# Keys spread by a 0/1 mask, token rows loaded ahead of the slot weights, the last output projections among the experts

**Profile.** How to read it: one execution, slowest core, us unless ns; L and a number is a source line. 1 busy time by engine, 2 the same in 40 slices (tenths; PEclk the granted TensorE clock), 3 DMA queues, 4 the chain that set the end, 5 groups by cost and what they waited for, 6 DMA issues and landing times.

```text
span 312.6 us, 8198 instructions
## 1 busy us (share of the span) xinstructions
PE 253.1 (81%) x3225; PEld 212.4 (68%) x3225; DVE 170.5 (55%) x434; ACT 81.4 (26%) x179; POOL 154.3 (49%) x171
## 2 busy tenths in 40 slices
PE   0399768995989986967989999999999999998000
PEld 0259334654478776856879989999999999997000
DVE  7993874452335687762364445454544454544094
ACT  4533523221222001100323243242333333341000
POOL 4837527777777777200035446463464635545300
PEclk9999998998699999997899999999999999999655
DMA  5995688969798878586967677786877879761398
GB/s 179 412 374 102 137 172 186 225 161 205 180 218 222 192 198 220 163 276 161 93 172 258 222 247 251 257 254 215 274 239 247 264 231 289 224 200 44 127 380 323
DMA packets 90197, 68.76 MB, mean 220 GB/s; under 512 B 65216, under 2 KB 74944, under 8 KB 90160
## 3 DMA queue, kind: packets, MB, share of 16 engines
q1 hardware_dynamic: 75648, 54.88, 62.6%
q0 software_dynamic: 4320, 9.15, 8.3%
q10 hardware_dynamic: 10192, 4.21, 5.6%
HBM read 43.61 MB, written 24.61 MB: 218 GB/s over the span
## 4 chain that ended last, share of the span: by engine, by line
PE 59%; DMA 13%; DVE 9%; SPq 6%; ACTq 5%; issue 4%; ACT 2%; POOL 1%; POOLq 0%; DVEq 0%
PE ps L989 19%; PE ps L998 19%; PE ps L875 5%; PE ps L860 5%; PE ps L893 4%; ACTq L484 4%; DMA vb<-ybuf 3%; DMA o_heads<-on 3%; DMA stage<-slots 3%; PE ps L849 2%; PE ps L979 2%; DMA qkv<-stage 2%; SPq L286 2%; DMA vb<-qkv 1%; ACT stage L461 1%
## 5 line engine op out<-in xcount | busy, mean ns | idle before, releaser
L441 POOL DMA_INDIRECT ybuf<-ex,dst_of x71 | 68.0, 957 | 96.4 <-DVE ex L815 82.3
L417 POOL DMA_INDIRECT slots<-xrow,slot x64 | 61.6, 963 | 24.7 <-issue 19.2
L989 PE MATMUL ps<-dif,wb 128*128 128x256 f32 (+1 forms) x320 | 70.6, 364 | 1.8 <-DVE xrow L787 1.2
L998 PE MATMUL ps<-wb,xrow 128*128 128x128 f32 x568 | 69.8, 275 | 0.0
L998 PEld LDWEIGHTS ps<-wb,xrow 128*128 128x128 f32 x568 | 66.6, 192 | 0.7
L989 PEld LDWEIGHTS ps<-dif,wb 128*128 128x128 f32 x320 | 54.5, 194 | 8.4 <-issue 2.1
L556 ACT ACTIVATE xrow<-ps,wb 128x256 f32<-128x256 f32 (+1 forms) x80 | 31.7, 447 | 83.6 <-PE ps L989 83.6
L787 DVE TENSOR_SCALAR xrow<-ps,wb 128x256 f32<-128x256 f32 (+1 forms) x80 | 32.6, 450 | 32.1 <-PE ps L989 32.1
L893 PE MATMUL ps<-vb,etz 128*32 128x72 f32 x1024 | 34.2, 302 | 5.4 <-DVE etz L739 2.8
L893 PEld LDWEIGHTS ps<-vb,etz 128*32 128x32 f32 x1024 | 31.8, 127 | 9.7 <-DVE etz L739 6.9
L875 PE MATMUL ps<-qk 64*32 64x128 f32 x1024 | 32.7, 394 | 4.5 <-ACT stage L464 3.1
(11 more groups left out here) (124 smaller groups left out, 196.4 us busy)
## 6 DMA issues: line engine op xcount, KB each, us to landing
wb<-in_wpack SPq DMA_DIRECT2D x40, 578.0 KB, 4.2
slots<-xg SPq DMA_DIRECT2D x1, 4795.0 KB, 20.6
qkv<-stage SPq DMA_DIRECT2D x17, 256.0 KB
qk<-qkv SPq DMA_DIRECT2D x64, 64.0 KB
vb<-ybuf SPq DMA_DIRECT2D x8, 512.0 KB, 6.8
xg<-slots SPq DMA_DIRECT2D x31, 128.0 KB, 4.2
xt<-in_x SPq DMA_DIRECT2D x4, 512.0 KB, 6.8
vb<-qkv ACTq DMA_DIRECT2D x64, 32.0 KB
```

The costliest lines, as they stand in the source:

```text
L417: pool.indirect_dma_start(out=slots, out_offset=bass.IndirectOffsetOnAxis(ap=slot[:, k, t:t + 1], axis=0), in_=xrow[:, t, :], in_offset=No ...
L441: pool.indirect_dma_start(out=ybuf, out_offset=bass.IndirectOffsetOnAxis(ap=dst_of[:, at + n:at + n + 1], axis=0), in_=ys[:, u % RING, n, ...
L989: mm(p_h[j][:, 0:n], wb[:, r, w1_at + j * P:w1_at + (j + 1) * P], xgT[:, r, 0:n], start=True, stop=True).then_inc(h_mm, 1)
L998: last = mm(p_y[u % 2][:, n * DM:(n + 1) * DM], hT[:, r, j, n * P:(n + 1) * P], wb[:, r, w2_at + j * DM:w2_at + (j + 1) * DM], start=(j == ...
```

**Starting point.**

| | before |
|---|---|
| median of 3 runs | 313.13 us (311.5 to 313.42) |
| profiled execution: its time, its span | 314.31 us, 312.6 us |
| PE busy | 253.1 us (81%) |
| DVE busy | 170.5 us (55%) |
| POOL busy | 154.3 us (49%) |
| ACT busy | 81.4 us (26%) |
| `qk<-qkv` transfers on SP | 64 |
| `vb<-qkv` transfers on ACT | 64 |
| POOL indirect transfers to `slots`, to `ybuf` | 64, 71 |

**Computes.**

```python
xn = _layernorm(x, axis=-1)
x = x + _L0_attn_ref(xn, ...) + _L0_ffn_ref(xn, ...)
# attention: b=4, s=1024, h=16, hd=8
scores = jnp.einsum('bshd,bstd->bsht', Q, K) / math.sqrt(hd)
attn = jax.nn.softmax(scores, axis=-1)
out = jnp.einsum('bsht,bstd->bshd', attn, V).reshape(b, s, dm) @ Wfc.T
# experts: E=8, top 2
gate_scores = softmax(x @ Wg + bg)
h = relu(x @ W1[e] + b1[e]); expert_out = h @ W2[e] + b2[e]
out = sum over the two best experts of expert_out * softmax(their gate scores)
```

**Change tried.**

- Keys of a chunk are loaded whole into a dense tile (two transfers for queries and keys in place of eight). They are then multiplied by a 0/1 mask into the 8 positions: 5 on ACT and 3 on DVE (chunk 0: all on DVE, ahead of the gate's arithmetic; chunk 1: 2 and 6). The dense tile shares memory with the zeros that fill `slots`, and later with the ring of slot rows `xg`.
- Four of each chunk's eight value transfers go from ACT to SP; values have a semaphore of their own. Projections of chunk 1 are issued among the token transposes.
- SP loads the first four tiles of slot rows and `metas` before it writes and gathers the attention of chunk 6. DVE computes `slot_weights` after the second tile's hidden layer, not the first's.
- Single-block tiles are tiles 11, 15, ..., 35, 38 and 39, in place of 3, 7, ..., 35. The output projection of chunk 6 comes in the step of tile 2, that of chunk 7 in the step of tile 4; that of chunk 5 before the last value product.
- POOL adds sets 3 and 6 of the expert rows at the end; DVE adds the other six.

```diff
+SINGLES = [*range(11, NU - 1, 4), NU - 2, NU - 1]
+ON_ACT, ON_ACT_FIRST = 5, 2
+ON_POOL = (3, 6)
...
-                at_least(sp, scores, 2 * (m - 1))
-                sp.wait_ge(written[m % STAGES], 48 * (m // STAGES + 1))
-                qk_v = qkv[m, 0:2].rearrange("k (j p x) -> j p k x", j=NJ, p=P // NJ)
-                for j in some:
-                    sp.dma_start(qk[j:P:NJ, b, 1:4 + j:2 + j].rearrange("p k h g -> p k (h g)"), qk_v[j]).then_inc(qk_loaded[b], 16)
+                at_least(sp, scores, 2 * (m - 1))
+                at_least(sp, spread_a, m - 2)
+                at_least(sp, spread_v, m - 1)
+                sp.wait_ge(written[m % STAGES], 32 * (m // STAGES + 1))
+                for k, to in ((0, qk[:, b, 1]), (1, keys[:, b])):
+                    sp.dma_start(to.rearrange("p h g -> p (h g)"), qkv[m, k].rearrange("(p x) -> p x", p=P)).then_inc(qk_loaded[b], 16)
...
             write_heads_of(0)
+            sp.wait_ge(filled, 32)
             sp.wait_ge(qk_zero[0], 1)
             load_queries_and_keys(0)
...
             for u in range(RING):
                 load_weights(u)
-            write_outputs(NC - 2)
-            gather_outputs(NC - 2)
+            sp.wait_ge(spread_a, NC - 1)
+            sp.wait_ge(spread_v, NC)
             sp.wait_ge(routed, 16 * TOP * NT)
             load_slots(0)
             load_slots(1)
             sp.dma_start(metas, slots_v[:, :, DM:ROW]).then_inc(metas_in, 16)
             load_slots(2)
             load_slots(3)
+            write_outputs(NC - 2)
+            gather_outputs(NC - 2)
             write_outputs(NC - 1)
             gather_outputs(NC - 1)
...
+            def spread_keys(m, some):            # ACT
+                b = m % 2
+                act.wait_ge(mask_ready, 2)
+                act.wait_ge(qk_loaded[b], 32 * (m // 2 + 1))
+                for j in some:
+                    last = nc.scalar.activation(qk[:, b, 3 + j], keys[:, b], ACT.Copy, scale=mask[:, j:j + 1])
+                last.then_inc(spread_a, 1)
...
+            def spread_keys(m, some):            # DVE
+                b = m % 2
+                dve.wait_ge(qk_loaded[b], 32 * (m // 2 + 1))
+                for j in some:
+                    last = v.tensor_scalar(qk[:, b, 3 + j], keys[:, b], mask[:, j:j + 1], None, ALU.mult)
+                last.then_inc(spread_v, 1)
+
+            dve.wait_ge(mask_ready, 2)
+            spread_keys(0, range(NJ))
             a, rs, second = (gm[:, k, :] for k in range(3))
...
             hidden(0)
-            slot_weights()
-            dve.wait_ge(dst_ready, 1)
-            add_attention(NC - 2)
             for u in range(1, NU):
                 hidden(u)
+                if u == 1:
+                    slot_weights()
+                    dve.wait_ge(dst_ready, 1)
                 outputs(u - 1)
-                if u == 3:
+                if u == 2:
+                    add_attention(NC - 2)
+                if u == 4:
                     add_attention(NC - 1)
```

More of the change, by code:

```diff
@@ L85, in build @@
         mod_e = sb("mod_e", [P, E])
+        mask_of = sb("mask_of", [P, 2, NJ])
+        mask = sb("mask", [P, NJ])
         tiles_of = sb("tiles_of", [P, 2, E])
@@ L124, in build @@
         zeros = xg[:].rearrange("p r n c -> p (r n c)")
+        keys = zeros.rearrange("p (b h g) -> p b h g", b=2, g=NG)
         scratch = wb[:].rearrange("p r n -> p (r n)")
@@ L184, in build @@
         mod_ready = sem("mod_ready")
+        mask_ready = sem("mask_ready")
         carry_ready = sem("carry_ready")
@@ L196, in build @@
         qk_loaded = sems("qk_loaded", 2)
+        spread_a = sem("spread_a")
+        spread_v = sem("spread_v")
+        v_written = sems("v_written", STAGES)
         v_loaded = sems("v_loaded", 2)
@@ L227, in build @@
         y_half = sem("y_half")
-        y_added = sem("y_added")
+        y_half_pool = sem("y_half_pool")
+        y_added = sems("y_added", SETS)
         stored = sem("stored")
@@ L235, in blocks @@
         def blocks(u):
-            if u % RING == RING - 1 and u // RING < SINGLE_TILES:
-                return PAIR_BLOCKS + u // RING, 1
-            return SH * (u - min(u // RING, SINGLE_TILES)), SH
+            if u in SINGLES:
+                return PAIR_BLOCKS + SINGLES.index(u), 1
+            return SH * (u - sum(w < u for w in SINGLES)), SH
         def blocks_out(u):
@@ L273, in write_head, with load_queries_and_keys, load_values @@
                     sp.dma_start(qkv[m, k].rearrange("(b p x) -> p b x", b=REGIONS, p=P),
-                                 stage[:, slot_, k, :].rearrange("p (b x) -> p b x", b=REGIONS)).then_inc(written[slot_], 16)
+                                 stage[:, slot_, k, :].rearrange("p (b x) -> p b x", b=REGIONS)).then_inc(v_written[slot_], 16)
             def write_heads_of(m):
-                for k in range(3 if m == 0 else 2):
+                for k in range(2):
                     write_head(m, k)
-            def load_queries_and_keys(m, some=range(NJ)):
+            def load_queries_and_keys(m):
                 b = m % 2
                 at_least(sp, scores, 2 * (m - 1))
-                sp.wait_ge(written[m % STAGES], 48 * (m // STAGES + 1))
-                qk_v = qkv[m, 0:2].rearrange("k (j p x) -> j p k x", j=NJ, p=P // NJ)
-                for j in some:
-                    sp.dma_start(qk[j:P:NJ, b, 1:4 + j:2 + j].rearrange("p k h g -> p k (h g)"), qk_v[j]).then_inc(qk_loaded[b], 16)
+                at_least(sp, spread_a, m - 2)
[3 more added lines that the diff above has]
+                    sp.dma_start(to.rearrange("p h g -> p (h g)"), qkv[m, k].rearrange("(p x) -> p x", p=P)).then_inc(qk_loaded[b], 16)
+            def load_values(m, some):
+                b = m % 2
+                at_least(sp, pv, m - 1)
+                sp.wait_ge(v_written[m % STAGES], 16 * (m // STAGES + 1))
+                v_v = qkv[m, 2].rearrange("(b t d x) -> b t d x", b=REGIONS, t=H, d=HD)
+                for n in some:
+                    row = 32 * (n % 4) + 16 * (n // 4)
+                    sp.dma_start(vb[row:row + H, b, n, 0:HD, :], v_v[n]).then_inc(v_loaded[b], 16)
             def write_outputs(m):
@@ L299, in _ @@
             write_heads_of(0)
+            sp.wait_ge(filled, 32)
             sp.wait_ge(qk_zero[0], 1)
             load_queries_and_keys(0)
+            write_head(0, 2)
             write_heads_of(1)
+            sp.wait_ge(qk_zero[1], 1)
+            load_queries_and_keys(1)
             write_heads_of(2)
-            sp.wait_ge(qk_zero[1], 3)
-            load_queries_and_keys(1)
+            sp.wait_ge(vb_zero[0], 1)
+            load_values(0, range(REGIONS))
             write_heads_of(3)
@@ L308, in _ @@
                 if m + 2 < NC:
-                    load_queries_and_keys(m + 2, range(0, NJ // 2))
+                    load_queries_and_keys(m + 2)
                 if m > 0:
                     write_outputs(m - 1)
-                if m + 2 < NC:
-                    load_queries_and_keys(m + 2, range(NJ // 2, NJ))
+                if m == 0:
+                    sp.wait_ge(vb_zero[1], 1)
+                load_values(m + 1, range(4, REGIONS))
                 if m + AHEAD < NC:
@@ L351, in _ @@
             for n in range(SETS):
-                sp.wait_ge(y_added, n + 1)
+                sp.wait_ge(y_added[n], 1)
                 sp.dma_start(out_v[:, SET * n:SET * (n + 1), :], xt[:, SET * n:SET * (n + 1), :]).then_inc(stored, 16)
@@ L371, in _ @@
             g.memset(zeros, 0.0).then_inc(fill_ready, 1)
-            g.memset(qk[:, 1, 3:3 + NJ // 2], 0.0).then_inc(qk_zero[1], 1)
+            for b in range(2):
+                g.memset(qk[:, b, 0:3:2], 0.0).then_inc(qk_zero[b], 1)
             rstds(0)
@@ L392, in _ @@
             rstds(3)
[L393 to L396, removed]
             g.memset(etz[:, :, :, :, 1, :].rearrange("p a b n k -> p (a b n) k"), 0.0).then_inc(etz_zero, 1)
@@ L442, in _ @@
                                             in_=ys[:, u % RING, n, :], in_offset=None).then_inc(y_out[u % RING], 16)
+            for i, n in enumerate(ON_POOL):
+                tiles_ = slice(SET * n, SET * (n + 1))
+                pool.wait_ge(y_in[n], 16)
+                pool.wait_ge(fc_added, NC)
+                g.tensor_tensor(xt[:, tiles_], xt[:, tiles_], y_of[:, tiles_, 0], ALU.add).then_inc(y_half_pool, 1)
+                pool.wait_ge(y_half_pool, i + 1)
+                g.tensor_tensor(xt[:, tiles_], xt[:, tiles_], y_of[:, tiles_, 1], ALU.add).then_inc(y_added[n], 1)
         @block.scalar
@@ L456, in stage_head @@
                 if k == 0:
-                    at_least(act, written[slot_], 48 * (m // STAGES))
+                    at_least(act, written[slot_], 32 * (m // STAGES))
+                    at_least(act, v_written[slot_], 16 * (m // STAGES))
                 act.wait_ge(proj_mm, i + 1)
@@ L460, in stage_head @@
                 if k < 2:
```

(93 more changed lines are left out.)

**Forecast.** The prediction took the hand-over to the experts, then PE, to bound the kernel. From 313.1 us it took 10 at the hand-over, added 2 for SP transfers, took 1.5 for single tiles and 0.5 for POOL sums: 303 us, range 297.5 to 309.

**Effect.** Change in run time: -1.0%.

| | before | after |
|---|---|---|
| median | 313.27 us (6 runs, 311.5 to 317.83) | 309.37 us (6 runs, 308.88 to 311.54) |
| ratio to before | | 0.9898, 95% interval 0.9852 to 0.9943 |
| profiled execution: time, span | 314.31 us, 312.6 us | 309.06 us, 307.3 us |
| PE, DVE, ACT, POOL busy | 253.1, 170.5, 81.4, 154.3 us | 250.4, 184.7, 99.8, 154.6 us |
| transfers that bring queries and keys | 64 | 16 |

The change makes the kernel 1.0% faster, about a third of what was forecast (303 us).

The account below looks back on a forecast made before the run.

Parts of the forecast that it names:

- The hand-over is the bound, from there PE: From attention and routing to the experts: a hand-over binds until the third hidden layer at 158.21 us, then PE until last outputs.
- Attention loses its waits and ends 6 us earlier: Attention: key and query issues fall from eight to two a chunk, the added multiplications fit beside PE; end 6 us earlier.
- The gate is moved by about 5 us, routing ends near 133 us and becomes the limit: Chunk 0: eight multiplications ahead of the gate move its start about 5 us from 30.72 us; routing ends near 133 us.
- Slot rows are asked for at 135 us: After routing: slot rows requested at 135 us, first transpose near 138.5 us, 9 us earlier; weights 8 us earlier.
- the 10 us of the sum: At the hand-over: weights 8 us earlier, and DVE blocking PE one hidden layer later (1.96 us), taken together as 10 us.
- The chunk 6 and 7 transfers ahead of tile 4's weights give back 2 us: On SP: chunk 6 and 7 transfers now stand ahead of tile 4's weights, a loss of about 2 us.
- Two single tiles at the end spare 1.5 us: At the end: two single tiles spare one or two scatters of 1.26 us each, a gain of 1.5 us.
- The sums on POOL bring at most 0.5 us: At the end: sums on POOL gain at most 0.5 us, since the last set waits for its load until 306.97 us.

**Why the prediction was right in direction and too large by 6 us.**

**Main cause.** The gain is made by the order of the work at the hand-over from attention to the experts: SP asks for the first slot rows before it writes and gathers the attention of chunk 6, and DVE's slot weights and two output projections come one or two tiles later. With that order undone the changed kernel took 1.0026 of before (0.9980 to 1.0071); the whole change measured 0.9898 (0.9852 to 0.9943). With the order alone in the kernel before it took 0.9855 (0.9721 to 0.9989), and with the single-block tiles moved as well 0.9846 (0.9773 to 0.9919). The gain is smaller than forecast because two other parts of the change take some of it back: the new treatment of chunk 0 ahead of the gate (0.9787, 0.9736 to 0.9839, with that part undone), and the sums on POOL, which lengthen the end by 1.9 us.

**"The hand-over is the bound, from there PE."** Right. The third hidden layer started at 149.85 us in place of 158.21 us, and from tile 4's layer to PE's last outputs both kernels took 122 us.

**"Attention loses its waits and ends 6 us earlier."** Right as to size: the last value product started 5.75 us earlier. Ahead of the gate DVE multiplied 128x512 in 0.41 us (eight in 3.26 us), less than the 0.69 us of a sum that was reckoned with; ACT took 0.71 us. For DVE the Trainium skill, "VectorE: DVE Perf Modes", section on the perf-mode tier table, lets `tensor_scalar` of fp32 in SBUF run at twice the rate and `tensor_tensor` at the single one; the trace agrees with 0.41 us against 0.69 us. The prediction did not see that these 6 us need the new order: with it undone, the write of chunk 6's attention took 8.89 us behind four weight loads, SP asked for the slot rows only at 144.17 us, and PE stood idle for 6.57 us.

**"The gate is moved by about 5 us, routing ends near 133 us and becomes the limit."** Right in mechanism, and the end near 133 us in part by luck. The gate moved by 3.43 us and the first routing transfer by 4.06 us (46.99 to 51.05); the last was issued at 132.35 us, 5.49 us later than before, as the 64 transfers also took 1.4 us longer. Nor were the multiplications all of the delay: PE's last gate product ended at 32.84 us in place of 30.62 us, with projections of chunk 1 now ahead of it, so by these rows the multiplications account for at most about 1.3 us of the 3.43 us, an estimate. With chunk 0 and the gate as before, and all else of the change kept, the kernel took 0.9787 of before, 1.1 points better. That is 3.5 us by the ratios, but 1.5 us by the medians (307.85 against 309.37 us, from different series), and 2.0 us at tile 4's layer in the profiles.

**"Slot rows are asked for at 135 us."** This was the first mis-sized term. They were asked for at 138.00 us, as SP could go on only 5.58 us after the last routing transfer began, where the sum had left some 2 us behind routing's end. The Trainium skill, "DMA: Bandwidth & Descriptors", section on the anatomy of a GpSimd transfer, puts the fixed part of a transfer at about 2 us; here, with four weight loads issued just ahead, the whole took 5.58 us, and the measurement decides. The first slot transpose came at 140.33 us in place of 138.5 us and the weights 6.58 us earlier in place of 8 us, so the hand-over brought 8.4 us in place of the 10 us of the sum. Of these, 1.5 us are a first hidden layer at the lower clock in the profile of before (3.48 us for a layer that takes 1.97 us at the higher; granted clock 0.69 from 147 to 150 us, after PE had waited 2.56 and 1.76 us). The profile of the changed kernel without the new order has it too (3.75 us, after a wait of 6.57 us), and none of the six profiles with the new order does. So it may belong to what the order gains; no run shows it apart.

**"The chunk 6 and 7 transfers ahead of tile 4's weights give back 2 us."** Right in kind: the chain from routing's end to tile 4 runs through SP's issues and transfers alone, and the lead shrinks from 8.36 to 5.85 us. Of these 2.5 us, 1.25 us are PE's waits for tile 4's rows and weights; the rest is mainly tile 3, which now has two blocks in place of one (its hidden layer takes 1.89 us in place of 1.06 us). So the transfers themselves cost 1.25 us.

**"Two single tiles at the end spare 1.5 us."** Nearly: 0.99 us, from PE's last outputs to the loads of the expert rows.

**"The sums on POOL bring at most 0.5 us."** Wrong in sign, and the second failed term: they lengthened the end. Beside POOL a DVE sum took 1.63 to 1.75 us in place of 0.69 us, and the stretch from the loads of the expert rows to the end grew from 19.11 to 20.56 us; with all sums on DVE it was 18.7 us. The Trainium skill, "GPSIMD Engine Reference", section 1 on specifications, says that the two engines share their interfaces to SBUF, with contention when a DVE instruction has two SBUF inputs; the trace agrees, as these sums have two.

Added up on the profiles: the sum gave 10 us in all. It lost 2.15 us at the hand-over (8 expected at tile 4, 5.85 measured), 2.46 us at the end (2 expected, -0.46 measured) and 0.09 us over the experts; 5.3 us remain. The medians differ by 3.9 us, as the profiled execution of before was 1.0 us slower than its median and that of the changed kernel 0.3 us faster.

What was not settled: whether the masks' work in chunks 1 to 7 is worth its engine time once the order is right. The value transfers moved to SP were not tried alone either. The whole change with chunk 0 and the gate as before measured 0.9787 and the order with the single tiles, without masks, 0.9846; the intervals (0.9736 to 0.9839, and 0.9773 to 0.9919) overlap.

**What to carry to other kernels.**

Before shortening a stage, look at what its successor really waits for: here a 256 KB write behind 2.3 MB of prefetched weights held the queue that fed the next stage, and the new way of placing keys gained nothing until the order of issue was changed (1.0026 of before without it). Ask for what the next stage needs before what is merely ready, and price a transfer that a queue waits on with everything in flight ahead of it. Work put ahead of a long serial producer (here 64 routing transfers, one every 1.26 us) delays its end: here 3.43 us at the gate became 5.49 us at routing's end. And a second engine helps with SBUF sums only where the first one isn't slowed by it.

**What the runs showed of the hardware.**

- POOL and DVE slow each other. A sum of 128x512 on DVE took 1.63 to 1.75 us beside a sum on POOL and 0.69 us alone; eight operations on token rows took 2.14 us with POOL idle (the kernel before), 3.27 us beside smaller POOL work (the changed kernel) and 6.72 us beside a POOL fill of 128x4096. It works the other way too: the 64 routing transfers spanned 79.9 us from the first start to the last in the kernel before, 81.3 us in the changed one and 82.4 us with chunk 0 and the gate as before and the masks of chunks 1 to 7 kept. There ten of them took 1.03 to 1.51 us each in place of 0.96 us.
- The clock can fall while PE has work, and where it falls matters. With the order and the single tiles alone, PE was busy for all of 15 to 45 us, and its clock was granted at 0.69 from 30 to 45 us, a mix of 1.2 and 2.4 GHz; eight gate products then took 1.71 us in place of 0.96 us, and routing began 4.4 us late. In the profile of the kernel before, whose instructions there are the same, the clock was 1.00 from 15 to 45 us and fell to 0.89 only from 45 to 60 us.
- A small transfer behind large ones is slow to complete: the 256 KB of `o_heads` landed 2.33 to 5.25 us after issue where no weight load stood just ahead, 6.12 us behind the weights in the kernel before, and 8.89 us in the changed one without the new order.
- Issue isn't always short: the two loads of slot rows behind that of `metas` kept SP for 5.90 us in the changed kernel and 9.77 us with the order and the single tiles alone, while the two ahead of it kept SP for 1.14 us and 1.03 us. That the short rows of `metas` are the reason was not tested.
